# Second attention of a two-layer block on one core: eight of a unit's 64 products for maxima go over ScalarE and GpSimd, and the values' product is issued in two halves

## The chip, the cores and the metric

The kernel runs on one core of a Trainium2 chip. The core has five engines that run beside each other, each through its own list of instructions in order: TensorE (matmuls; PE in the profile), VectorE (DVE), ScalarE (ACT), GpSimd (POOL) and SyncE (SP), which issues transfers. They meet at semaphores. TensorE writes to PSUM, 128 partitions by eight banks of 512 float32 columns; VectorE and ScalarE read PSUM, and GpSimd works on SBUF. The metric is the time of one execution in microseconds (us).

## The reference

Four sequences of 1024 tokens, 128 channels each, pass two layers. Each layer is an attention and a feed-forward part with modulated layer norms around them. The change is in the second layer's attention:

```python
attn = jnp.einsum('bhqd,bhkd->bhqk', q, k) * scale      # 16 heads of 8 channels
attn = jax.nn.softmax(attn, axis=-1)
out = jnp.einsum('bhqk,bhkd->bhqd', attn, v)
```

So for each of 4 sequences and 16 heads there are 1024 x 1024 scores. A softmax is safe only when the largest score of a query has been taken off before the exponential, so a maximum over 1024 keys is needed for each query.

## The kernel before

The first attention, its experts, the projections to q, k and v, and, after the second attention, routing, experts and the output are untouched, save one renamed semaphore. The second attention is cut into 16 units: a sequence and four heads, in two pairs. Each unit's scores are computed twice.

First for the maxima: `max_scores` (line 1137) makes for a pair, a tile of 128 queries, half of the keys and one head of the pair a product of 128 queries by 512 keys in one of three banks (`MAXBANKS`); 64 such products are a unit's items 0 to 63. q and k stand as sums of bfloat16 terms, so the contraction has 48 rows, and the two heads of a pair lie in rows 0 and 64 of the array and run beside each other. `reduce_item` (line 1703) takes the maximum over 512 keys on VectorE into a column of `m_2`. `join_maxima` joins both halves of the keys into `m_n`, GpSimd splits `m_n` in three bfloat16 terms (`maximum_parts`, lines 578 to 586), and TensorE puts them beside q (`max_turn`, lines 1150 and 1153: ten matmuls); ScalarE copies the result to `QM` (`max_row`, line 785).

Then for the softmax, in 32 steps for a unit. A step takes 128 keys, 512 queries and one pair: `scores` (line 1166) makes two products with the maxima taken off, in two of four banks; ScalarE takes both to an exponential in one instruction (line 802) into one of six buffers in `PB`. Every second step `values` (line 1180) multiplies the exponentials of four heads by the values and a column of ones, four float32 matmuls in four column tiles into bank 6, which adds up 16 steps (512 queries). Then ScalarE copies bank 6 to `o_sb` (line 791), TensorE turns it (`sums_turn`, line 884), and VectorE divides by the sums (`divide`, lines 1715 and 1718). `v_unit` holds the values of a unit, copied by GpSimd (line 566).

The order is written by hand. While unit u goes through its steps, two items of later units are issued in each step, 16 items ahead (`AHEAD`): item 0 of unit u + 2 at step 24 of unit u, item 16 of unit u + 1 at step 0. `count_banks` runs through that order beforehand, gives each item the bank that comes free first, and notes for each the read that has to be done first. TensorE's step is: an item, two scores, an item, and in odd steps the values' product. `max_turn` follows steps 12 and 28, `sums_turn` steps 5 and 21. 80 items stand ahead of the first step.

Of the kernel before, what the change touches and what calls it, by code (L numbers as in the profile page):

```python
# [9 lines left out]
ALU = mybir.AluOpType  # L10
# [46 lines left out]
PBUFS = 6  # L57
MAXBANKS = (4, 5, 7)
# [25 lines left out]
def adaln_two_layers(nc, io):  # L84
    ctx = ExitStack()
    with ctx:
# [64 lines left out]
        PB = R[:, KS_W + PAIRS_W // 2:KS_W + PAIRS_W // 2 + PBUFS * 2 * BLK]  # L151

# [11 lines left out]
        def part(n, dt=F32):  # L164
# [96 lines left out]
            filled_sb ident_made band_made sel_made tri_made  # L261
# [8 lines left out]
            d_maxfill d_maxread d_nmax d_nstep d_nm3 d_fill d_read d_pv d_osb d_orec  # L270
# [41 lines left out]

        def count_banks():

            fill, read, bank_of, free = {}, {}, {}, {}
            frees = {which: 0 for which in MAXBANKS}

            def take(key):
                which = min((w for w in MAXBANKS if frees[w] is not None), key=lambda w: frees[w])
                fill[key], bank_of[key], free[key], frees[which] = len(fill), which, frees[which], None  # L320

            def give(key):
                read[key] = len(read)
                frees[bank_of[key]] = read[key] + 1

            def item(u, i):
                take((u, i))
                give((u, i))
# [19 lines left out]
            return fill, read, bank_of, free  # L348

        FILL, READ, BANK, FREE = count_banks()  # L350
# [94 lines left out]
        def _(pool):  # L445
# [29 lines left out]
            for k in range(3):  # L475
# [9 lines left out]
                               pattern=[[1, P]], channel_multiplier=-1).then_inc(M["tri_made"], 1)  # L485
# [5 lines left out]

            pool.memset(minus_half[:, :], -0.5).then_inc(M["filled_sb"], 1)
# [99 lines left out]
            for pair in range(2):  # L592
                maximum_parts(0, pair)
            for u in range(1, UNITS):
                if u >= 2:
                    stage_values(u // NG, u % NG)
                for pair in range(2):
                    maximum_parts(u, pair)
# [48 lines left out]
        def _(act):  # L647
# [144 lines left out]

            def exp_unit(u):
                nxt = u < UNITS - 1
                for s in range(STEPS):
                    step = u * STEPS + s
# [12 lines left out]

            for pair in range(2):  # L810
                max_row(0, 0, pair)
            for u in range(UNITS):
# [67 lines left out]
        def _(pe):  # L880
# [245 lines left out]
            def max_scores(u, i):  # L1126
# [5 lines left out]
                if FREE[u, i]:  # L1132
                    pe.wait_ge(M["d_maxread"], FREE[u, i])
# [36 lines left out]
            def values(k):  # L1170

                u, qh, kt = k // (2 * BT), k // BT % 2, k % BT
                pe.wait_ge(M["d_read"], ring(u, 2 * k % STEPS + 1, u < UNITS - 1) + 1)
# [763 lines left out]
```

## Time and profile before

| | us |
|---|---|
| three runs: median (lowest to highest) | 1683.44 (1682.23 to 1684.09) |
| the profiled execution | 1679.3 |
| its span, first to last instruction | 1677.5 |
| products for maxima ahead of the first step | 653.5 to 707 |
| steps with products for maxima in them | 707 to 1333.5 |
| steps of the last unit without them | 1333.5 to 1380 |
| VectorE's maxima (line 1703), 1024 of them | 633.7 busy, 0.682 each |
| ScalarE's exponentials (line 802), 512 of them | 498.3 busy, 1.022 each |
| values' matmuls (line 1180), 2048 records of 1024 matmuls | 268.6 busy |

The second attention thus takes 653.5 to 1380 us of the span. A row of the profile names the engine, the line, the operation and what it writes and reads; busy times of overlapping instructions count once, so that a mean of 0.682 and a pitch below it go together. A matmul's record lasts until its result has landed, and the next can stream meanwhile, so starts say more of TensorE than its busy time.

### The profile page before, as it was taken

To read this page: it belongs to the slowest core of one execution; us is meant where nothing else is said; L and a number is where in the kernel's file an instruction comes from. 1 tells how busy PE (TensorE), PEld (TensorE's weight loads), DVE (VectorE), ACT (ScalarE), POOL (GpSimd) and SP (SyncE) were. 2 spreads that over 40 slices of the span, in tenths; PEclk is the share of its full clock that TensorE was granted. 3 is DMA by queue.
4 is the path that set the end of the run, shared out by engine and by line. 5 is a ranking of instruction groups with operands and counts; after the bars stand their busy time and mean duration, and the time that the engine had idled before them with its cause. 6 is when DMAs were issued, how large, how long until landed. Compare 5 with 4: busy or idle time off the path is not lost.

```text
span 1677.5 us, 22693 instructions
## 1 busy us (share of the span) xinstructions
PE 1440.7 (86%) x7356; PEld 616.1 (37%) x7356; DVE 1067.9 (64%) x2627; ACT 955.0 (57%) x1264; POOL 323.3 (19%) x455
## 2 busy tenths in 40 slices
PE   4776499999979997999999999999999986409992
PEld 2555255555546662122222222222222224306661
DVE  3432566655533325899999999999999706513334
ACT  1342377666644441188777777787778883204551
POOL 4001100000044431000000000000000003753552
PEclk9996599999989997599999999999999997559996
DMA  9920000000003325000000000000000010123425
GB/s 290 191 61 1 0 1 1 1 1 1 1 12 82 88 82 114 0 20 20 20 19 17 13 21 17 17 17 19 20 20 1 2 51 12 50 84 85 109 55 168
DMA packets 67565, 74.78 MB, mean 45 GB/s; under 512 B 8272, under 2 KB 54385, under 8 KB 67071
## 3 DMA queue, kind: packets, MB, share of 16 engines
q1 hardware_dynamic: 63103, 65.39, 14.5%
q0 software_dynamic: 4352, 8.02, 1.6%
q8 instruction: 56, 0.92, 0.2%
q14 instruction: 54, 0.44, 0.1%
HBM read 37.38 MB, written 36.75 MB: 44 GB/s over the span
## 4 chain that ended last, share of the span: by engine, by line
PE 54%; DVE 28%; issue 8%; POOL 4%; ACT 3%; DMA 2%; SPq 0%; DVEq 0%; POOLq 0%; ACTq 0%
DVE m L1703 22%; PE banks L1180 7%; PE banks L1137 6%; PE banks L1023 6%; PE banks L1091 5%; PE banks L1315 4%; PE banks L1323 3%; PE banks L890 3%; PE banks L891 3%; PE banks L892 3%; POOL slot_rows L619 3%; PE banks L884 3%; PE banks L1166 2%; PE banks L908 2%; PE banks L1046 1%
## 5 line engine op out<-in xcount | busy, mean ns | idle before, releaser
L1703 DVE TENSOR_REDUCE m<-banks 128x1 f32<-128x512 f32 x1024 | 633.7, 682 | 34.9 <-PE banks L1137 34.9
L802 ACT ACTIVATE shared<-banks 128x1024 f32<-128x1024 f32 x512 | 498.3, 1022 | 134.9 <-PE banks L1166 134.9
L1137 PE MATMUL banks<-shared 48*128 48x512 bf16 x1024 | 355.4, 403 | 26.9 <-DMA shared<-k_parts 10.0
L1166 PE MATMUL banks<-shared 51*128 51x512 bf16 x1024 | 277.7, 384 | 4.4 <-ACT shared L802 3.5
L1180 PE MATMUL banks<-shared,v_unit 128*9 128x512 f32 x2048 | 268.6, 596 | 0.9 <-ACT shared L802 0.5
L1137 PEld LDWEIGHTS banks<-shared 48*128 48x128 bf16 x1024 | 78.7, 94 | 430.5 <-DVE m L1703 383.1
L1581 DVE TENSOR_TENSOR shared<-shared,banks 128x512 f32<-128x512 f32 x128 | 87.9, 687 | 94.4 <-ACT shared L731 76.0
L1023 PE MATMUL banks<-shared,moe_w 128*128 128x512 f32 x288 | 146.7, 592 | 0.0
L722 ACT ACTIVATE shared<-banks 128x512 f32<-128x512 f32 x144 | 85.8, 596 | 89.2 <-PE banks L892 89.2
L872 ACT ACTIVATE shared<-banks,ffn_b 128x360 f32<-128x360 f32 x96 | 53.8, 560 | 108.4 <-PE banks L1315 107.4
L890 PE MATMUL banks<-part,up_lo 128*128 128x512 f32 x144 | 106.1, 737 | 0.0
L578 POOL TENSOR_SCALAR m<-m_n 128x16 bf16<-128x16 f32 x32 | 10.0, 312 | 483.6 <-DVE m_n L1699 483.6
L490 POOL TENSOR_TENSOR rstd<-veps,minus_half 128x4 f32<-128x4 f32 (+1 forms) x28 | 31.0, 1108 | 371.5 <-DVE veps L1368 371.5
L884 PE MATMUL banks<-ident,shared 128*128 128x128 f32 x288 | 51.8, 321 | 49.5 <-DVE shared L1372 41.7
L641 POOL DMA_INDIRECT token_rows<-shared x72 | 76.7, 1065 | 76.3 <-DVE shared L1831 58.3
L731 ACT ACTIVATE shared<-shared 128x512 f32<-128x512 f32 x128 | 80.9, 632 | 8.7
L1315 PE MATMUL banks<-shared,ffn_w 128*128 128x360 f32 x192 | 75.2, 476 | 0.7 <-DVE shared L1824 0.7
L890 PE MATMUL banks<-part,m_lo 128*128 128x512 f32 x96 | 71.5, 745 | 2.9 <-POOL part L505 2.9
L1323 PE MATMUL banks<-shared,V 128*128 128x360 f32 x192 | 73.4, 466 | 0.0
L884 PEld LDWEIGHTS banks<-ident,shared 128*128 128x128 f32 x288 | 41.2, 169 | 71.9 <-issue 41.7
L619 POOL DMA_INDIRECT slot_rows<-moe_w,shared x64 | 63.1, 986 | 18.9 <-issue 18.9
L1166 PEld LDWEIGHTS banks<-shared 51*128 51x128 bf16 x1024 | 55.3, 94 | 30.0 <-ACT shared L802 24.0
(253 smaller groups left out, 1899.5 us busy)
## 6 DMA issues: line engine op xcount, KB each, us to landing
slot_rows<-far_row SPq DMA_DIRECT2D x1, 8910.0 KB, 64.9
shared<-slot_rows SPq DMA_DIRECT2D x16, 556.9 KB, 6.5
q_parts<-shared SPq DMA_DIRECT2D x48, 128.0 KB, 2.3
k_parts<-shared SPq DMA_DIRECT2D x48, 128.0 KB, 2.3
shared<-q_parts SPq DMA_DIRECT2D x64, 96.0 KB, 2.6
shared<-k_parts SPq DMA_DIRECT2D x64, 96.0 KB, 2.7
token_rows<-zero_row SPq DMA_DIRECT2D x1, 4096.0 KB, 75.7
shared<-token_rows SPq DMA_DIRECT2D x16, 256.0 KB, 5.7
```

What stands on the lines that cost most here:

```text
L619: pool.indirect_dma_start(slot_rows, bass.IndirectOffsetOnAxis(ap=g_index.bitcast(I32)[:, 2 * t + k:2 * t + k + 1], axis=0), h_rows[:, t * ...
L802: act.activation(PB[:, p0:p0 + 2 * BLK], bank(pair_of_banks, 2), ACT.Exp, scale=SCALE1).then_inc(M["d_read"], 1)
L884: last = pe.transpose(PS[:, dst_bank * BLK + t * P:dst_bank * BLK + (t + 1) * P], tile_of(src, t), ident[:, :])
L890: pe.matmul(dst, w_lo, x_hi, start=start, stop=False)
L1023: pe.matmul(bank(6 + half), down_w[:, w], b_g[d % HELD0], start=(d == 0), stop=(d == N0 - 1))\
L1137: pe.matmul(bank(BANK[u, i]), QS[rows, q0:q0 + P], KS[rows, k0:k0 + BLK], start=True, stop=True)\
L1166: last = pe.matmul(bank(first + hh), KS[rows, k0:k0 + P], QM[rows, q0:q0 + BLK], start=True, stop=True)
L1180: last = pe.matmul(PS[32 * j:32 * j + VW, 6 * BLK:7 * BLK], v_unit[u % 2][:, (kt * G + j) * VW:(kt * G + j + 1) * VW], PB[:, p0:p0 + BLK], ...
L1315: pe.matmul(bank(2 + n % 3)[:, 0:COLS], ffn_w1[:, w], x_T[blk % 2], start=True, stop=True).then_inc(M["x_up"], 1)
L1323: pe.matmul(bank(5 + blk % 2)[:, 0:COLS], ffn_w2[:, w], x_g[n % HELD2], start=(c == 0), stop=(c == C1 - 1))\
L1581: dve.tensor_tensor(b_g[c % HELD0], f_s[c % 2], bank(4 + c % 2), ALU.mult).then_inc(M["b_hid"], 1)
L1703: dve.tensor_reduce(m_2[:, i:i + 1], bank(BANK[u, i]), AX_X, ALU.max).then_inc(M["d_maxread"], 1)
```

## The change

Of a unit's items eight, numbers 0, 2, 12, 14, 32, 34, 44 and 46, are no longer reduced by VectorE. ScalarE copies their bank to SBUF (`copy_item`, into four buffers `CB` in `moe_w`, which is free in this stage), at the start of the step that issues them, ahead of its exponential. Items 0 and 2 (12 and 14, ...) hold the same 128 queries of one head, against the two halves of the keys. GpSimd folds the two copies to 256 columns: z plus the larger of a - z and 0 is the larger of both, in three instructions, over 512 columns and then over 256 (`fold`). VectorE takes the maximum over those 256 columns 16 items after the first of the two (`SHORT`), into the first one's column; the second's column holds a very low constant from the start. A bank that was copied comes free with the copy, so `count_banks` notes `d_copied` in place of `d_maxread` there.

The values' product is issued in two halves of 256 queries, one in each step; only the first of 512 queries' eight (`kt == 0`), which clears the bank, stays whole, and the step behind it then has none. Each last half is thus one step later than the product was, and ScalarE's copies to `o_sb` move from behind the exponentials of steps 1 and 17 to behind those of steps 2 and 18.

```diff
+COPIED = (0, 12, 32, 44)
+SHORT = {begin + 16: begin for begin in COPIED}
...
+            def fold(u, begin):
...
+                pool.wait_ge(M["d_copied"], COPY[u, begin + 2] + 1)
+                for level in range(2):
+                    w = BLK >> level
+                    a, z = cb[:, 0:w], cb[:, BLK:BLK + w] if level == 0 else cb[:, w:2 * w]
+                    done = j * 6 + level * 3
+                    pool.tensor_tensor(a, a, z, ALU.subtract).then_inc(M["d_folded"], 1)
+                    pool.wait_ge(M["d_folded"], done + 1)
+                    pool.tensor_scalar(a, a, 0.0, None, ALU.max).then_inc(M["d_folded"], 1)
+                    pool.wait_ge(M["d_folded"], done + 2)
+                    pool.tensor_tensor(a, a, z, ALU.add).then_inc(M["d_folded"], 1)
...
             for u in range(1, UNITS):
                 if u >= 2:
                     stage_values(u // NG, u % NG)
-                for pair in range(2):
-                    maximum_parts(u, pair)
+                maximum_parts(u, 0)
+                fold(u, COPIED[2])
+                fold(u, COPIED[3])
+                maximum_parts(u, 1)
+                if u + 1 < UNITS:
+                    fold(u + 1, COPIED[0])
+                    fold(u + 1, COPIED[1])
...
+            def copy_item(u, i):
+                if copied_at(i) is None:
+                    return
+                act.wait_ge(M["d_maxfill"], FILL[u, i] + 1)
+                if u and i in COPIED:
+                    act.wait_ge(M["d_maxread"], READ["short", u - 1, i] + 1)
+                half = (i not in COPIED) * BLK
+                act.activation(CB[copied_at(i)][:, half:half + BLK], bank(BANK[u, i]), ACT.Copy).then_inc(M["d_copied"], 1)
...
-                    if s == 1 and u:
+                    if s == 2 and u:
                         sums_out(u - 1, 1)
-                    if s == 17:
+                    if s == 18:
                         sums_out(u, 0)
...
+                if half and kt == 0:
+                    return
+                w = BLK // 2 if kt else BLK
                 for j in range(G):
...
-                    if s % 2 and step >= 3:
-                        values((step - 3) // 2)
+                    if step >= 3:
+                        values((step - 3) // 2, 1 - s % 2)
...
             def reduce_item(u, i):
-                dve.wait_ge(M["d_maxfill"], FILL[u, i] + 1)
-                dve.tensor_reduce(m_2[:, i:i + 1], bank(BANK[u, i]), AX_X, ALU.max).then_inc(M["d_maxread"], 1)
+                if copied_at(i) is None:
...
+                if i in SHORT:
+                    begin = SHORT[i]
+                    dve.wait_ge(M["d_folded"], 6 * (u * len(COPIED) + COPIED.index(begin) + 1))
+                    dve.tensor_reduce(m_2[:, begin:begin + 1], CB[copied_at(begin)][:, 0:BLK // 2], AX_X, ALU.max)\
+                       .then_inc(M["d_maxread"], 1)
```

On TensorE two steps in the middle of a unit stood like this before: items are L1137, scores L1166, the values' product L1180.

```order
L1137 MATMUL banks<-shared 128x512 [waits d_maxread]
L1166 MATMUL banks<-shared 128x512 [waits d_read]
L1166 MATMUL banks<-shared 128x512
L1137 MATMUL banks<-shared 128x512 [waits d_maxread] x2
L1166 MATMUL banks<-shared 128x512 [waits d_read]
L1166 MATMUL banks<-shared 128x512
L1137 MATMUL banks<-shared 128x512 [waits d_maxread]
L1180 MATMUL banks<-shared,v_unit 9x512 [waits d_read]
L1180 MATMUL banks<-shared,v_unit 9x512 x3
```

Now steps 9 and 10 of a unit read as follows (items L1198, scores L1227, the values' product L1245).

```order
L1198 MATMUL banks<-shared 128x512 [waits d_maxread]
L1227 MATMUL banks<-shared 128x512 [waits d_read]
L1227 MATMUL banks<-shared 128x512
L1198 MATMUL banks<-shared 128x512 [waits d_copied]
L1245 MATMUL banks<-shared,v_unit 9x256 [waits d_read]
L1245 MATMUL banks<-shared,v_unit 9x256 x3
L1198 MATMUL banks<-shared 128x512 [waits d_maxread]
L1227 MATMUL banks<-shared 128x512 [waits d_read]
L1227 MATMUL banks<-shared 128x512
L1198 MATMUL banks<-shared 128x512 [waits d_copied]
L1245 MATMUL banks<-shared,v_unit 9x256 x4
```

Every step has four matmuls of 256 columns behind its second item, and an item that takes over a copied bank waits for ScalarE.

On ScalarE the second half of a unit's steps stood like this before: exponentials L802, QM's copy L785, the copy to o_sb L791.

```order
L802 ACTIVATE shared<-banks 128x1024 [waits d_pv,d_fill] x11
L785 ACTIVATE shared<-banks 128x1024 [waits d_fill]
L802 ACTIVATE shared<-banks 128x1024 [waits d_pv,d_fill] x5
L791 ACTIVATE o_sb<-banks 128x512 [waits d_maxread,d_pv]
```

Now steps 3 to 18 read as follows (exponentials L858, copies of items L845, QM's copy L830, o_sb L836).

```order
L858 ACTIVATE shared<-banks 128x1024 [waits d_pv,d_fill] x5
L845 ACTIVATE moe_w<-banks 128x512 [waits d_maxread,d_maxfill]
L858 ACTIVATE shared<-banks 128x1024 [waits d_pv,d_fill]
L845 ACTIVATE moe_w<-banks 128x512 [waits d_maxfill]
L858 ACTIVATE shared<-banks 128x1024 [waits d_pv,d_fill] x4
L830 ACTIVATE shared<-banks 128x1024 [waits d_fill]
L858 ACTIVATE shared<-banks 128x1024 [waits d_pv,d_fill]
L845 ACTIVATE moe_w<-banks 128x512 [waits d_maxread,d_maxfill]
L858 ACTIVATE shared<-banks 128x1024 [waits d_pv,d_fill]
L845 ACTIVATE moe_w<-banks 128x512 [waits d_maxfill]
L858 ACTIVATE shared<-banks 128x1024 [waits d_pv,d_fill] x4
L836 ACTIVATE o_sb<-banks 128x512 [waits d_maxread,d_pv]
```

Four copies stand in the eight steps around QM's copy, and none in the other eight; the table for Exp, which was loaded behind the first two copies to QM, is now loaded behind the four copies for unit 1 that follow them.

## Rows read from the trace of the kernel before

**Rows 1.** The page: the chain that ended last, by line.

```profile
DVE m L1703 22%; PE banks L1180 7%; PE banks L1137 6%; PE banks L1023 6%; PE banks L1091 5%; PE banks L1315 4%; PE banks L1323 3%; PE banks L890 3%; PE banks L891 3%; PE banks L892 3%; POOL slot_rows L619 3%; PE banks L884 3%; PE banks L1166 2%; PE banks L908 2%; PE banks L1046 1%
```

**Rows 2.** Timeline of GpSimd, two units: start, length, what, [idle before].

```profile
1007.36 0.42 POOL L566 COPY v_unit<-V 128x288 f32<-128x288 f32 x1 [9.92 <-PE banks L1180]
1016.71 0.31 POOL L578 TENSOR_SCALAR m<-m_n 128x16 bf16<-128x16 f32 x1 [8.92 <-DVE m_n L1699]
...
1018.40 0.31 POOL L586 TENSOR_SCALAR m<-m_r 128x16 bf16<-128x16 f32 x1 [0.16 <-POOL m_r L584]
...
1049.89 0.42 POOL L566 COPY v_unit<-V 128x288 f32<-128x288 f32 x1 [9.92 <-PE banks L1180]
```

**Rows 3.** Windows: length, busy (count) of five engines, PEclk, DMA share, GB/s.

```profile
653.50:707.00 53.50, 51.03 (x104) 10.08 (x104) 48.23 (x83) 3.35 (x4) 2.78 (x10) 0.50 0.22 39
...
1004.72:1047.26 42.54, 41.43 (x290) 9.39 (x286) 40.65 (x71) 34.02 (x37) 3.20 (x11) 1.00 0.06 20
```

**Rows 4.** Waits between 720 and 1300 us: total, times, longest.

```profile
PEld banks L1137 <- DVE m L1703: 316.3, 531, 0.9
...
DVE m L1703 <- PE banks L1137: 18.0, 55, 0.4
```

**Rows 5.** Timeline of TensorE, two steps.

```profile
1004.73 0.39 PE L1137 MATMUL banks<-shared 48*128 48x512 bf16 x1
...
1005.23 0.60 PE L1166 MATMUL banks<-shared 51*128 51x512 bf16 x2
1005.90 0.39 PE L1137 MATMUL banks<-shared 48*128 48x512 bf16 x1
1006.22 1.05 PE L1180 MATMUL banks<-shared,v_unit 128*9 128x512 f32 x8
1007.20 0.39 PE L1137 MATMUL banks<-shared 48*128 48x512 bf16 x1
```

**Rows 6.** Timeline of VectorE, from the first item.

```profile
654.14 19.82 DVE L1703 TENSOR_REDUCE m<-banks 128x1 f32<-128x512 f32 x33 [10.01 <-PE banks L1137]
```

**Rows 7.** Timeline of ScalarE, at four places.

```profile
724.18 1.02 ACT L785 ACTIVATE shared<-banks 128x1024 bf16<-128x1024 f32 x1
...
1005.37 1.94 ACT L802 ACTIVATE shared<-banks 128x1024 f32<-128x1024 f32 x2 [0.53 <-PE banks L1166]
...
1350.14 11.22 ACT L802 ACTIVATE shared<-banks 128x1024 f32<-128x1024 f32 x12 [0.54 <-PE banks L1166]
1361.24 0.60 ACT L791 ACTIVATE o_sb<-banks 128x512 f32<-128x512 f32 x1
1361.72 3.79 ACT L802 ACTIVATE shared<-banks 128x1024 f32<-128x1024 f32 x4
```

**Rows 8.** Timeline at a turn, and at sums with the division.

```profile
723.09 0.39 PE L1150 MATMUL banks<-shared,identb 112*128 112x512 bf16 x1
...
724.08 0.39 PE L1137 MATMUL banks<-shared 48*128 48x512 bf16 x1
...
1012.13 0.66 PE L884 MATMUL banks<-ident,o_sb 128*128 128x128 f32 x4
1012.82 0.26 DVE L1715 RECIPROCAL o_rec<-banks 128x16 f32<-128x16 f32 x1 [0.25 <-PE banks L884]
1013.32 1.28 DVE L1703 TENSOR_REDUCE m<-banks 128x1 f32<-128x512 f32 x2
```

**Rows 9.** Groups by form: busy, mean ns of one, idle before.

```profile
L548 POOL TENSOR_TENSOR shared<-shared 128x512 f32<-128x512 f32 x16 | 21.6, 1350 | 80.7 <-DVE shared L1654 80.7
L552 POOL TENSOR_TENSOR shared<-shared 128x512 bf16<-128x512 f32 x16 | 18.5, 1157 | 1.3
L550 POOL CAST shared<-shared 128x512 bf16<-128x512 f32 x16 | 9.8, 612 | 2.1
...
L1703 DVE TENSOR_REDUCE m<-banks 128x1 f32<-128x512 f32 x1024 | 633.7, 682 | 34.9 <-PE banks L1137 34.9
L1546 DVE TENSOR_REDUCE shared<-shared 128x4 f32<-128x128 f32 x8 | 2.3, 287 | 0.8
```

More of the change, by code:

```diff
@@ L151, in adaln_two_layers @@
         PB = R[:, KS_W + PAIRS_W // 2:KS_W + PAIRS_W // 2 + PBUFS * 2 * BLK]
+        CB = [moe_w[:, i * 2 * BLK:(i + 1) * 2 * BLK] for i in range(len(COPIED))]
         up_hi, up_lo = rounded("up_hi", "V9", 0, N0 * P), rounded("up_lo", "moe_w", 0, N0 * P)
@@ L347, in count_banks @@
             sums(UNITS - 1, 1)
-            return fill, read, bank_of, free
-        FILL, READ, BANK, FREE = count_banks()
+            return fill, read, bank_of, free, copy
+        FILL, READ, BANK, FREE, COPY = count_banks()
         block = ctx.enter_context(nc.Block())
@@ L490, in inverse_root @@
                 pool.tensor_tensor(rstd[:, 0:n], veps[:, 0:n], minus_half[:, 0:n], ALU.pow).then_inc(M["norm_rstd"], 1)
+            for begin in COPIED:
+                last = pool.memset(m_2[:, begin + 2:begin + 3], GONE)
             pool.memset(minus_half[:, :], -0.5).then_inc(M["filled_sb"], 1)
@@ L590, in _ @@
                 stage_values(0, g)
-            for pair in range(2):
-                maximum_parts(0, pair)
+            def fold(u, begin):
+                j = u * len(COPIED) + COPIED.index(begin)
+                cb = CB[j % len(COPIED)]
+                pool.wait_ge(M["d_copied"], COPY[u, begin + 2] + 1)
[8 more added lines that the diff above has]
+                    pool.tensor_tensor(a, a, z, ALU.add).then_inc(M["d_folded"], 1)
+                    if level == 0:
+                        pool.wait_ge(M["d_folded"], done + 3)
+            fold(0, COPIED[0])
+            fold(0, COPIED[1])
+            maximum_parts(0, 0)
+            fold(0, COPIED[2])
+            fold(0, COPIED[3])
+            maximum_parts(0, 1)
+            fold(1, COPIED[0])
+            fold(1, COPIED[1])
             for u in range(1, UNITS):
@@ L808, in exp_unit @@
                         max_row(u + 1, (u + 1) % NG, TURN_AT.index(s))
+            for i in range(UNIT_MAX):
+                copy_item(0, i)
             for pair in range(2):
                 max_row(0, 0, pair)
+            for i in range(AHEAD):
+                copy_item(1, i)
             for u in range(UNITS):
@@ L1220, in _ @@
                 unit(u)
-            values(UNITS * 2 * BT - 1)
+            values(UNITS * 2 * BT - 2, 1)
+            for half in range(2):
+                values(UNITS * 2 * BT - 1, half)
             sums_turn(UNITS - 1, 1)
```

66 lines of the change are left out of this document (42 added, 24 removed).

## The prediction

> **What bounds the kernel now.** I read the page first, then the windows, the waits, and last the timeline of single steps. On the page the reader is to see that the largest line of the chain that ended last is VectorE's maximum over a product, with 22% [rows 1]. The windows tell where: in a unit of the second attention (42.53 us, from one copy of v_unit to the next [rows 2]) VectorE is busy 40.65 us, TensorE 41.43 and ScalarE 34.02 [rows 3]. TensorE's busy time is not work at its peak, so the waits decide: between 720 and 1300 us its weight loads for the maxima waited for VectorE 531 times, 316.3 us in all, VectorE for TensorE only 18.0 us [rows 4]. So VectorE paces, but not alone. The timeline shows two steps in 2.47 us, 1004.73 to 1007.20 [rows 5]. Packed as in the stretch from 654 us, 33 maxima take 19.82 us [rows 6], so (19.82 - 0.68) / 32 = 0.598 us each, and four 2.39. The missing 0.08 is a ring through three banks: a product is ready for its maximum 0.42 us after it starts (0.39 and a semaphore), the maximum frees the bank 0.74 later (0.68 and a semaphore), the last product of the pair starts, the values' product follows 0.32 after it and holds TensorE 0.98 [rows 5]. 0.42 + 0.74 + 0.32 + 0.98 = 2.46, the measured period.
>
> **The change, part by part.** I call steps 8-15 and 24-31 of a unit copy stretches (each issues products 32-47 or 0-15, of which four are copied) and steps 0-7 and 16-23 plain stretches (16 products, none copied, two short maxima, one division). One of each makes a half unit, 21.27 us now.
>
> VectorE loses four maxima of 0.598 and gains two over 256 columns. No row has that shape; 128 columns in four groups took 0.287 and 512 took 0.682 [rows 9], so 0.29 to 0.68, and I take 0.36 as column counts divide it, less the overlap seen above. Saved: 4 x 0.598 - 2 x 0.36 = 1.67 us a half unit.
>
> ScalarE gains four copies of 512 columns. The o_sb copy has that shape: the next exponential starts 0.48 after it (1361.24 to 1361.72), I take 0.50 [rows 7]. Exponentials run at (11.22 - 1.02) / 11 = 0.93 [rows 7]. A copy stretch is then 8 x 0.93 + 4 x 0.50 + 0.93 for the copy of QM = 10.4 us of ScalarE, as long as the stretch: here ScalarE has no room left.
>
> TensorE issues the values' product in halves. The ten matmuls of a turn (2048 columns of bf16) take 0.99 us [rows 8], so 512 columns at most 0.25, more likely 0.22; of the 0.32 ahead of a values' product some 0.10 is thus not streaming, nor is about as much of the 0.98 behind. A half costs 0.10 + 0.88 / 2 = 0.54; bounds 0.49 (everything halves) and 0.65 (a third does not). A step without waits is 0.23 + 0.32 + 0.54 = 1.09 us, and two are 2.18 where two before were 0.50 + 0.23 + 0.32 + 0.98 = 2.03. On such a gap the Trainium skill speaks against the change: TensorEngine Tiling (Array Packing), section Key Properties, says that a change of the tiling mode drains TensorE, and each added half makes one change to column tiles and one back. The trace agrees with about 0.1 us for each; by the rule seven added halves would cost 7 x 0.2 = 1.4 us of TensorE a half unit where the rows above make it 7 x 0.15 = 1.1, and the sum below would be 1686 if all of the 0.3 fell on the path.
>
> GpSimd gains a fold of six instructions for each pair of copies. Two-input ones over 512 columns took 1.157 and 1.350 [rows 9]; the maximum with a constant lies between the cast's 0.612 [rows 9] and those; half widths at half to 0.6 of it. 2 x 1.16 + 0.7 + 2 x 0.68 + 0.46 + 6 x 0.1 for the waits = 5.4 us; with every instruction at 1.35 and 0.8 it is 7.1. Four are 22 us of a unit's 42. What hides a fold: it can start when the second copy is done and the m_n parts ahead of it on GpSimd are through (1016.71 to 1018.71, 2.0 us [rows 2]), and its short maximum is due 8.0 us later for the first fold of a stretch and 9.2 for the second by the schedule below. Beyond 8 us each late microsecond stops VectorE.
>
> **The schedule of a half unit**, worked from these terms in the order in which each engine issues; an exponential starts 0.64 after its scores (1004.73 to 1005.37 [rows 5, 7]), the sums' turn holds TensorE 0.6 and the division VectorE 0.5 [rows 8]. Time 0 is the first product of step 24, when VectorE still has two maxima queued. Starts of the steps: 0, 1.46 (the second product waits for a maximum's bank), 2.55, 3.63, 4.72 (1.09 each, TensorE alone), 6.79 (a turn of 0.99 [rows 8]), 7.88 (waits for QM's copy), 9.06, 10.27 (waits for the copy of product 12, which stands behind an exponential on ScalarE). The plain stretch starts with VectorE idle and ScalarE 1.3 us late: 11.70, 12.85, 13.93. At step 3 a new stall comes in. The last half of a values' product ends in step 2, so the o_sb copy was moved behind the exponential of step 2; it ends at 15.01, and the first product of the next 512 queries, still whole, waits for it from 14.49 to 15.07. Behind it on TensorE stand the products of step 4, for which VectorE idles 0.65. Then 16.05, 16.50 (no half in step 4), 18.66 (sums, division and a bank wait), 19.87, 21.12, again VectorE's pace. So a half unit goes from 21.27 to 21.12: of the 1.67 us saved 0.15 is left, since the copy stretch is held by ScalarE's 10.4 (1.3 of them end behind it) and by TensorE's 8 x 1.09 + 0.99 = 9.7, and the plain stretch by VectorE's 16 x 0.598 + 2 x 0.36 + 0.5 = 10.8, which it starts idle. What is late next is ScalarE in the one and VectorE in the other, and three banks carry little of the slack across.
>
> **The sum.** Units 0 to 14 hold 29 copy stretches with the plain ones behind them: 29 x -0.15 = -4.4 us. Ahead of them 80 products at VectorE's pace (653.5 to 707 us [rows 3]): 16 products with four copied can take 7.7 us in place of 9.57 (three banks, each held some 1.35 us: 0.74 and, at TensorE's low clock of 0.50 [rows 3], an estimated 0.39 + 0.22 for a product), the next 16 take 0.7 more; twice, and once more for unit 1's first 16: -2.3 - 1.9 = -4.2. ScalarE's table load for Exp now stands behind the last of these copies, where it lay in a wait before: +0.8. The last unit has no maxima left and runs at ScalarE's 0.93 [rows 7]; there the o_sb stall costs 0.6 twice, and the last halves 0.2: +1.4. The memsets and renamed semaphores are early on GpSimd, in its waits: 0. Sum -6.4 us. Against the profiled execution's own 1679.3 us that is 1672.9; the median of the three runs is 4.1 us above that execution, and put on it the sum gives 1683.4 - 6.4 = 1677 us, a gain of 0.4%. What a measurement of this kernel can tell from no change is about 0.2%, 3.4 us.
>
> **Rivals.**
> 1. Slack does carry, and the busiest engine sets the unit. VectorE would need 40.65 - 8 x 0.598 + 4 x 0.36 = 37.3 us a unit, ScalarE 34.02 + 8 x 0.5 = 38.0, TensorE some 37.5. At VectorE's present density, 40.65 of 42.53, that is 39.8 a unit and -2.7 x 14.5 = -39 - 2 = 1642 us. For it: exponentials have six buffers, and TensorE waits for banks now. Against: scores have two pairs of banks and maxima three, so no engine can run much over one step ahead.
> 2. Slower: the halves hold TensorE longer than 0.54. Six steps of each half unit are at TensorE's own 1.09. With x more for each half, 29 x 6x = 174x; from x = 0.04 nothing is gained, from x = 0.06 it is slower by more than 0.2%. At the bound of 0.65, x = 0.11, it is +19 - 6 = 1696 us. For it: every half adds weight loads as many as a whole, and two changes of tiling. Against: inside a whole product the second four matmuls follow at stream speed.
> 3. Slower: folds come late. At 9 us a fold, 1 us late on one fold of each half unit, it is +29 - 6 = 1706 us. The rows reach 7.1 us, so it is unlikely.
>
> **How the numbers follow.** My forecast 48%, its own range 1664 to 1688 (0.3 us a half unit either way); rival 1 21%, rival 2 24%, rival 3 and its like 7%. The range that holds eight in ten reaches from 1645 to 1699. Faster by over 0.2%: rival 1 and two thirds of my forecast, 0.53; within it: the better part of the rest, 0.17; slower: rivals 2 and 3, 0.30.
>
> **What would show it.** Right: 56 x 16 maxima over 512 and 64 short ones near 0.4 us; in a half unit VectorE idle in the copy stretch, ScalarE near 0.93 + 0.50 without gaps there; a values' half some 0.54 before the next product; a wait of the whole product for o_sb of some 0.5 us twice a unit; the pitch of v_unit's copies near 42.2 us. Wrong: a pitch under 41 (rival 1), halves of 0.6 and more (rival 2), short maxima waiting for the fold on GpSimd (rival 3), or TensorE's granted clock off the 1.00 (its higher level) that a unit has now [rows 3].

## The result, and the profile after

The changed kernel takes 1675.09 us (median of 10 runs, 1673.04 to 1679.99) beside 1681.87 us of the kernel before (10 runs, 1680.14 to 1684.09): a ratio of 0.9962, with a 95% interval of 0.9952 to 0.9973. That is 6.8 us or 0.4% faster; 1677 was predicted. The profiled execution took 1673.71 us with a span of 1672.0, 5.5 less than the span before.

The chain that ended last, by engine and then by line, is no longer led by VectorE's maxima, which were 22% of it [rows 1] and are 3% (L1774):

```profile
PE 71%; DVE 9%; issue 8%; ACT 5%; POOL 4%; DMA 2%; SPq 0%; DVEq 0%; POOLq 0%; ACTq 0%
PE banks L1245 16%; PE banks L1198 11%; PE banks L1083 5%; PE banks L1227 5%; PE banks L1151 5%; PE banks L1385 4%; PE banks L1393 3%; PE banks L950 3%; PE banks L951 3%; PE banks L952 3%; PE banks L944 3%; DVE m L1774 3%; POOL slot_rows L664 2%; PE banks L968 2%; ACT shared L858 1%
```

The waits between 720 and 1300 us (total, times, longest) say the same [rows 4]. TensorE's loads for the maxima (now L1198) waited 316.3 us for VectorE, now 124.4; VectorE waited 18.0 for TensorE, now 57.0; and a new row shows the whole values' product (L1245) waiting for o_sb once a half unit.

```profile
PEld banks L1198 <- DVE m L1774: 124.4, 260, 0.9
...
DVE m L1774 <- PE banks L1198: 57.0, 138, 0.6
ACT shared L858 <- PE banks L1227: 46.3, 81, 0.8
...
PEld banks L1198 <- ACT moe_w L845: 16.9, 56, 0.4
PE banks L1245 <- ACT o_sb L836: 15.2, 27, 0.6
```

A window as long as a unit (length, busy and count of PE, PEld, DVE, ACT, POOL, granted clock, DMA share, GB/s) shows what the edits did to the engines: VectorE 37.34 us where it had 40.65, ScalarE 37.52 for 34.02, GpSimd 28.29 for 3.20 [rows 3], at the same granted clock of 1.00. The unit itself went only from 42.53 to 42.12.

```profile
1000.00:1042.12 42.12, 40.66 (x399) 11.64 (x399) 37.34 (x66) 37.52 (x45) 28.29 (x36) 1.00 0.07 20
```

The groups of the new instructions between 720 and 1300 us (busy, mean ns of one, idle before them): a copy, a short maximum, a whole product and a half, and three of the fold's six forms.

```profile
L1245 PE MATMUL banks<-shared,v_unit 128*9 128x256 f32 x3092 | 239.5, 381 | 0.0
L620 POOL TENSOR_SCALAR moe_w<-moe_w 128x512 f32<-128x512 f32 x56 | 83.3, 1488 | 4.9
...
L618 POOL TENSOR_TENSOR moe_w<-moe_w 128x512 f32<-128x512 f32 x56 | 71.4, 1274 | 17.7 <-ACT moe_w L845 17.7
...
L845 ACT ACTIVATE moe_w<-banks 128x512 f32<-128x512 f32 x110 | 66.8, 608 | 0.0
...
L620 POOL TENSOR_SCALAR moe_w<-moe_w 128x256 f32<-128x256 f32 x55 | 46.5, 846 | 4.8
...
L1245 PE MATMUL banks<-shared,v_unit 128*9 128x512 f32 x216 | 28.2, 593 | 15.2 <-ACT o_sb L836 15.2
L1778 DVE TENSOR_REDUCE m<-moe_w 128x1 f32<-128x256 f32 x55 | 22.5, 409 | 0.0
```

Where the 5.5 us of span went, from marks that both traces have (in us; the first product for maxima, the first exponential, those of step 8 in units 1 and 14, the last copy to o_sb, the end):

| stretch | before | after | difference |
|---|---|---|---|
| start to first product for maxima | 653.52 | 654.29 | +0.8 |
| to the first exponential | 53.46 | 52.46 | -1.0 |
| to step 8 of unit 1 | 53.80 | 52.74 | -1.1 |
| 13 units, to step 8 of unit 14 | 552.94 | 547.62 | -5.3 |
| to the last copy to o_sb | 62.88 | 62.30 | -0.6 |
| to the end | 300.88 | 302.56 | +1.7 |

The first and the last row hold no code that the change touches, save one renamed semaphore. In these two kernels and the runs below, none of which changes those parts further, the first lies between 653.2 and 656.7, the last between 300.9 and 304.4: a span from one profile holds some microseconds of that kind, so the attention is compared by its own rows and kernels by their medians. The kernel before has the shortest last stretch of all, by 1.1 us; whether part of the 1.7 belongs to the change stays open. In the attention it is 8.0 us.

### The profile page after: what moved, and what is told of

Its sections match the earlier page's. It is cut to its first block, busy times and chain, and to the rows that moved or that the text cites. A ratio compares the mean times of both kernels' runs of the same rounds, so it can differ in the third digit from the quotient of the medians.

```text
span 1672.0 us, 26789 instructions
## 1 busy us (share of the span) xinstructions
PE 1428.4 (85%) x9148; PEld 652.6 (39%) x9148; DVE 1015.5 (61%) x2563; ACT 1012.4 (61%) x1392; POOL 725.6 (43%) x843
## 4 chain that ended last, share of the span: by engine, by line
PE 71%; DVE 9%; issue 8%; ACT 5%; POOL 4%; DMA 2%; SPq 0%; DVEq 0%; POOLq 0%; ACTq 0%
PE banks L1245 16%; PE banks L1198 11%; PE banks L1083 5%; PE banks L1227 5%; PE banks L1151 5%; PE banks L1385 4%; PE banks L1393 3%; PE banks L950 3%; PE banks L951 3%; PE banks L952 3%; PE banks L944 3%; DVE m L1774 3%; POOL slot_rows L664 2%; PE banks L968 2%; ACT shared L858 1%
## 5 line engine op out<-in xcount | busy, mean ns | idle before, releaser
L1774 DVE TENSOR_REDUCE m<-banks 128x1 f32<-128x512 f32 x896 | 566.2, 683 | 85.3 <-PE banks L1198 77.3
L858 ACT ACTIVATE shared<-banks 128x1024 f32<-128x1024 f32 x512 | 506.9, 1039 | 55.5 <-PE banks L1227 53.5
L1198 PE MATMUL banks<-shared 48*128 48x512 bf16 x1024 | 350.9, 403 | 18.6 <-DMA shared<-k_parts 9.9
L1245 PE MATMUL banks<-shared,v_unit 128*9 128x256 f32 (+1 forms) x3840 | 311.8, 397 | 19.0 <-ACT o_sb L836 18.5
L1227 PE MATMUL banks<-shared 51*128 51x512 bf16 x1024 | 290.1, 385 | 0.2 <-ACT shared L830 0.2
L1198 PEld LDWEIGHTS banks<-shared 48*128 48x128 bf16 x1024 | 85.8, 94 | 307.6 <-DVE m L1774 169.1
L620 POOL TENSOR_SCALAR moe_w<-moe_w 128x512 f32<-128x512 f32 (+1 forms) x128 | 149.4, 1167 | 11.2
L618 POOL TENSOR_TENSOR moe_w<-moe_w 128x512 f32<-128x512 f32 (+1 forms) x128 | 128.2, 1001 | 38.8 <-ACT moe_w L845 33.8
L622 POOL TENSOR_TENSOR moe_w<-moe_w 128x512 f32<-128x512 f32 (+1 forms) x128 | 127.6, 997 | 10.7
L1245 PEld LDWEIGHTS banks<-shared,v_unit 128*9 128x9 f32 x3840 | 58.1, 88 | 166.4 <-issue 119.1
L845 ACT ACTIVATE moe_w<-banks 128x512 f32<-128x512 f32 x128 | 77.4, 606 | 37.2 <-PE banks L1198 37.2
```

Source lines behind the costliest of these rows:

```text
L618: pool.tensor_tensor(a, a, z, ALU.subtract).then_inc(M["d_folded"], 1)
L620: pool.tensor_scalar(a, a, 0.0, None, ALU.max).then_inc(M["d_folded"], 1)
L622: pool.tensor_tensor(a, a, z, ALU.add).then_inc(M["d_folded"], 1)
L858: act.activation(PB[:, p0:p0 + 2 * BLK], bank(pair_of_banks, 2), ACT.Exp, scale=SCALE1).then_inc(M["d_read"], 1)
L1198: pe.matmul(bank(BANK[u, i]), QS[rows, q0:q0 + P], KS[rows, k0:k0 + BLK], start=True, stop=True)\
L1227: last = pe.matmul(bank(first + hh), KS[rows, k0:k0 + P], QM[rows, q0:q0 + BLK], start=True, stop=True)
```

## The experiments

Each run was timed in three rounds beside the kernel before. For all kernels one figure is read from the trace: the pitch of a half unit, from the starts of ScalarE's copies to o_sb, the first to the 29th, divided by 28. It was steady to 0.01 us in all but two of the kernels (run 7 swings by 0.08 and run 8 by 0.15 from one half unit to the next). Put side by side, with the runs numbered as below:

| half unit, us | whole product every second step | halves, first product in step 3 | halves, first product in step 4 |
|---|---|---|---|
| no copies | 21.27 (before) | 20.87 (run 1) | 20.58 (run 6) |
| four pairs where the change has them | 21.38 (run 2) | 21.06 (the change) | 20.59 (run 3) |
| four pairs spread over the stretches | 21.25 (run 9) | 20.81 (run 4) | 19.74 (run 5) |

**Run 1, halves only.** `COPIED` is empty, GpSimd's folds are gone.

```diff
-COPIED = (0, 12, 32, 44)
+COPIED = ()
```

> The changed kernel without the copies: VectorE takes all 64 maxima of a unit again, GpSimd folds nothing, the values' product stays in two halves with the o_sb copies behind steps 2 and 18. Theory (what a half unit takes is the sum of its stretches, each at its own busiest engine): halves leave TensorE at 1.09 us a step, below VectorE's 2 x 0.598 = 1.20, so a copy stretch without copies takes about 9.8 us in place of 10.3 and a plain one VectorE's 16 x 0.598 + 0.5 + 0.65 of idle at the o_sb stall = 10.7: about 20.5 us a half unit against 21.06 of the changed kernel and 21.27 before, 1682 - 28 x 0.7 = some 1662 us, faster than the changed kernel. Rival (the gain of the changed kernel comes from the maxima taken off VectorE, and the halves only cost, by their drains): 21.3 us or more a half unit, 1682 to 1690 us.

Measured: 1671.12 us, ratio 0.9937 (0.9921 to 0.9954), 20.87 us a half unit. It is faster than the changed kernel, as the theory had it, by less than it said (20.5 us and 1662). So the gain of the change comes from the halves, 0.40 us a half unit, and the copies take 0.19 of that back.

**Run 2, copies only.** The values' product and the copies to o_sb stand as before.

```diff
-                    if step >= 3:
-                        values((step - 3) // 2, 1 - s % 2)
+                    if s % 2 and step >= 3:
+                        values((step - 3) // 2)
```

> The change without the halves: eight products of a unit copied by ScalarE and folded by GpSimd, the values' product whole in every second step and the o_sb copies behind steps 1 and 17, as before. Theory (the whole product's 0.98 us on TensorE is a link of the ring through three banks, so fewer maxima on VectorE do not shorten a plain stretch, and copy stretches stay at ScalarE's 10.4): 21.0 to 21.3 us a half unit, 1675 to 1684 us, and the exponentials wait for scores as before. Rival (copies alone give the gain, since VectorE's 1.67 us a half unit come off the path): below 20.6 us a half unit, under 1665 us.

Measured: 1684.96 us, ratio 1.0019 (1.0010 to 1.0029), 21.38. The rival fell: some 1.7 us less of VectorE's work in a half unit, four maxima of 0.598 for two short ones of 0.33, made it 0.11 longer. The pitch is 0.08 above the theory's range, the time 1 us above.

**Run 3, the first product a step later.** The values' product that clears bank 6 is issued in step 4 and 20, where the change has none, in place of 3 and 19.

```diff
-                if half == 0:
+                if half == 0 and kt == 0:
+                    return
+                if half == (kt == 0):
                     pe.wait_ge(M["d_read"], ring(u, 2 * k % STEPS + 1, u < UNITS - 1) + 1)
...
-                if half and kt == 0:
-                    return
```

> The changed kernel with one move on TensorE: the first values' product of 512 queries, still whole, is issued in step 4 (20) and not in step 3 (19), so that it no longer waits for the o_sb copy. Theory (the wait of about 0.6 us stops TensorE once a half unit and leaves VectorE idle for 0.65 where VectorE paces): 20.5 us a half unit in place of 21.06, 28 x 0.5 = 14 us, about 1661 us, and a further 1 us in the last unit. Rival (ScalarE is late there anyway, and what is won is given back at the next turn or in the copy stretch): 21.0 us, 1673 to 1676 us.

Measured: 1661.69 us, ratio 0.9881 (0.9864 to 0.9897), 20.59: the theory, to 1 us. The wait for o_sb is a wait on the path; moving one product by a step takes a further 13 us off, twice what the change gave.

**Run 4, the copies spread.** Eight copies, four folds and 60 maxima as in the change, but in other places.

```diff
-COPIED = (0, 12, 32, 44)
-SHORT = {begin + 16: begin for begin in COPIED}
+COPIED = (0, 16, 32, 48)
+SHORT = {16: 0, 31: 16, 48: 32, 63: 48}
```

> The changed kernel with the copied pairs spread: products 0 and 2, 16 and 18, 32 and 34, 48 and 50 of a unit, so that each stretch of eight steps has two copies and one short maximum where copy stretches had four copies and plain ones two short maxima; the second and fourth short maximum come 15 products after their first copy. Number of copies, folds and maxima is unchanged. Theory (slack is not carried from one stretch to the next): a stretch with a turn is at most TensorE's 8 x 1.09 + 0.99 = 9.7, one without VectorE's 14 x 0.598 + 0.36 + 0.5 + 0.65 = 9.9, so 19.6 to 20.3 us a half unit, 28 x 1.1 = 31 us less than the changed kernel, 1635 to 1653 us. Rival (slack carries, the loads of a whole unit decide): those loads are the same, 21.06 us a half unit, 1672 to 1678 us.

Measured: 1669.85 us, ratio 0.9927 (0.9910 to 0.9944), 20.81. Neither: 0.25 us a half unit where 0.8 to 1.5 was expected. What ate it stands in the waits between 720 and 1300 us. The copies of steps 0 and 1, 16 and 17 now lie right ahead of ScalarE's copy to o_sb, the product that needs it waits 0.9 us in place of 0.6, and VectorE waits for products up to 1.2 us:

```profile
DVE m L1774 <- PE banks L1198: 52.8, 56, 1.2
...
PE banks L1245 <- ACT o_sb L836: 25.0, 28, 0.9
```

**Run 5, spread and a step later.** The edits of runs 3 and 4 together; in `values`, and in the table:

```diff
+                if half == 0 and kt == 0:
+                    return
...
+COPIED = (0, 16, 32, 48)
```

> Copied pairs spread over the four stretches and the whole values' product a step later, both together. In the run with spread pairs alone TensorE waited for o_sb 25.0 us in all between 720 and 1300 us, 28 times. Theory (the two edits take away waits at different places and add up): 20.81 - 0.47 = 20.34 us a half unit, about 1656 us. Rival (they take away the same microseconds): 20.6 us, 1661 to 1664 us, as with the later product alone.

Measured: 1636.47 us, ratio 0.9728 (0.9710 to 0.9745), 19.74. Twice as good as the theory that the two add up: -0.25 and -0.47 alone, -1.32 together. Of VectorE's timeline (start, length, what, count) one half unit is shown, 988.34 to 1008.08. Only one maximum has idle time noted ahead of it, 0.61 us at the turn; delays below 0.08 us don't show so, since a record lasts 0.68 and maxima in a row start every 0.60.

```profile
988.01 3.81 DVE L1775 TENSOR_REDUCE m<-banks 128x1 f32<-128x512 f32 x6
...
992.40 2.47 DVE L1775 TENSOR_REDUCE m<-banks 128x1 f32<-128x512 f32 x4
994.79 0.41 DVE L1779 TENSOR_REDUCE m<-moe_w 128x1 f32<-128x256 f32 x1
995.23 0.17 DVE L1770 TENSOR_TENSOR m_n<-m 128x16 f32<-128x16 f32 x1
995.33 5.07 DVE L1775 TENSOR_REDUCE m<-banks 128x1 f32<-128x512 f32 x8
1001.00 3.68 DVE L1775 TENSOR_REDUCE m<-banks 128x1 f32<-128x512 f32 x6 [0.61 <-PE banks L1198]
1004.60 0.41 DVE L1779 TENSOR_REDUCE m<-moe_w 128x1 f32<-128x256 f32 x1
```

The waits between 720 and 1300 us have lost the row for o_sb, and VectorE's for products went from the 52.8 us of run 4 to 17.7. That is 35 us less over 28 half units, 1.25 each, about what the pitch lost (1.07).

```profile
DVE m L1775 <- PE banks L1198: 17.7, 29, 0.7
```

Run 3, with the copies in the change's places, keeps 40.7 of the change's 57.0 us.

```profile
DVE m L1775 <- PE banks L1198: 40.7, 113, 0.6
```

So runs 4 and 5 differ because the wait for o_sb leaves VectorE without work for up to 1.2 us a half unit, and what the copies take off VectorE is lost there. That not all of it comes back without the wait, run 6 shows.

**Run 6, halves, a step later, no copies.**

```diff
-COPIED = (0, 12, 32, 44)
+COPIED = ()
...
+                if half == 0 and kt == 0:
+                    return
```

> No copies and no folds, the values' product in halves and the whole one a step later. Theory (the copies cost more than they save, 21.06 against 20.87 us a half unit with and without them, and the o_sb wait costs 0.47 whatever else runs): 20.87 - 0.47 = 20.40 us a half unit, about 1657 us, some 4 us under the same kernel with copies (1661.7). Rival (without copies VectorE's own 64 maxima are the bound of the stretch with the o_sb wait, and what TensorE wins there VectorE does not follow): 20.7 us or more, 1665 to 1671 us, so that copies become worth something once the wait is gone.

Measured: 1661.94 us, ratio 0.9879 (0.9862 to 0.9896), 20.58. Between the two: the o_sb wait gave 0.29 and not 0.47, since VectorE's own 32 maxima now pace the half unit; it waits for products only once in it, for 0.55 us (15.3 us in 28 waits). Beside this run the spread copies of run 5 gain 0.84 us a half unit, half of the 1.7 that they take off VectorE; VectorE has more gaps with them, not fewer. The windows from 900 to 1200 us show it, first of this run, then of run 5: VectorE busy for 290.27 of 300 us with ScalarE at 252.97, against 282.34 and 280.93 with the copies spread.

```profile
900.00:1200.00 300.00, 297.04 (x2894) 86.10 (x2890) 290.27 (x512) 252.97 (x262) 23.77 (x82) 1.00 0.07 20
```

```profile
900.00:1200.00 300.00, 299.69 (x3016) 87.71 (x3013) 282.34 (x501) 280.93 (x335) 215.81 (x268) 1.00 0.08 23
```

**Run 7, every copy twice.**

```diff
                 half = (i not in COPIED) * BLK
+                if COPY[u, i]:
+                    act.wait_ge(M["d_twice"], COPY[u, i])
+                act.activation(moe_w[:, 8 * BLK:9 * BLK], bank(BANK[u, i]), ACT.Copy).then_inc(M["d_twice"], 1)
```

> The changed kernel with every copy of ScalarE made twice, first into a spare place, then as now; the bank comes free after the second. Four times about 0.48 us more of ScalarE a half unit, and each copied bank is held that much longer. Theory (ScalarE and the banks that wait for it hold a copy stretch, which is why taking four maxima off VectorE won nothing there): nearly all of it shows, 1.5 to 2.0 us a half unit, 42 to 56 us, 1717 to 1731 us. Rival (ScalarE has slack in a copy stretch, TensorE holds it): below 0.8 us a half unit, under 1698 us.

Measured: 1727.84 us, ratio 1.0269 (1.0252 to 1.0287), 22.81. Of the 1.9 us of ScalarE that were added to a half unit 1.75 show. In the copy stretch as the change places it, ScalarE and the banks that it holds have no room left. TensorE's products wait for copies 61.9 us in their loads, where it was 16.9, and in run 7 also in the matmuls themselves:

```profile
PEld banks L1201 <- ACT moe_w L848: 61.9, 77, 0.9
...
PE banks L1201 <- ACT moe_w L848: 24.7, 77, 0.4
```

**Run 8, two pairs, in the plain stretches.** Run 3's kernel with another table:

```diff
+COPIED = (16, 48)
+SHORT = {31: 16, 63: 48}
```

> Whole values' product a step later, and only two pairs of a unit copied, products 16 and 18, 48 and 50, in the plain stretches, where VectorE paces; the copy stretches have no copies any more. Theory (a copy pays where VectorE is the bound and costs where ScalarE or TensorE is): between 19.9 and 20.3 us a half unit, under both the kernel with four pairs spread and the one without copies; 1645 to 1656 us. Rival (every copy costs by its place in ScalarE's order, wherever it stands): above the kernel without copies and below the one with four pairs.

Measured: 1662.83 us, ratio 0.9875 (0.9856 to 0.9894), 20.62 (20.54 and 20.69). Both expectations missed. VectorE lost 0.87 us of work a half unit (two maxima of 0.598 for one short one of 0.33, from its start to that of the next) and won nothing: at the copies it now runs dry. On its timeline the last of the seven maxima in the first row below and the first of the four in the second start 1.09 us apart, and the one behind 0.84, in place of 0.60: 0.73 of the 0.87 are idle there.

```profile
1017.58 4.30 DVE L1763 TENSOR_REDUCE m<-banks 128x1 f32<-128x512 f32 x7 [0.55 <-PE banks L1186]
1022.28 2.74 DVE L1763 TENSOR_REDUCE m<-banks 128x1 f32<-128x512 f32 x4 [0.40 <-PE banks L1186]
```

**Run 9, spread, with whole products.** The placing of run 4, the values' product and o_sb as before the change.

```diff
+COPIED = (0, 16, 32, 48)
...
+                    if s % 2 and step >= 3:
+                        values((step - 3) // 2)
```

> Copied pairs spread over the four stretches, but the values' product whole in every second step and the o_sb copies behind steps 1 and 17, as before the change; here no product waits for o_sb. Theory (the whole product's hold of TensorE is a link of the ring through three banks, so no placing of the copies can pay without the halves): 21.0 to 21.4 us a half unit, 1674 to 1685 us, where the same placing with halves and without the o_sb wait made 19.74 and 1636.5. Rival (it was the even placing that paid, and the halves matter little): 20.3 us or less, under 1656 us.

Measured: 1682.29 us, ratio 1.0004 (0.9994 to 1.0014), 21.25. The theory: neither placing of the copies pays while a whole product lies between two products for maxima (0.02 us here, -0.11 in run 2).

**Run 10, the sums' turn beside the copies.** Run 5 with one edit.

```diff
-SUMS_AT = (5, 21)
+SUMS_AT = (9, 25)
```

> The kernel with spread pairs and the whole product a step later, with the turn of the sums moved from steps 5 and 21 to steps 9 and 25, the second of the two steps in which ScalarE has a copy. Theory (in those steps ScalarE needs 2 x 1.38 us and TensorE only 2 x 1.09, so the turn's 0.6 us of TensorE lies beside ScalarE, where in step 5 it made the step 1.68): 19.1 to 19.3 us a half unit in place of 19.74, 28 x 0.55 = 15 us, about 1621 us. Rival (the turn takes a bank for maxima and VectorE's 0.5 us of division with it, and costs the same wherever it stands): 19.7 us or more, 1635 us or more.

Measured: 1637.21 us, ratio 0.9737 (0.9719 to 0.9754), 19.78. The rival. By the exponentials' starts step 5 became shorter by 0.59 us, and the four steps from 25 through the turn behind step 28 longer by 0.64 together. TensorE's products for maxima show the same 0.59 on both sides: step 21 takes 1.68 us with the turn and 1.09 without, step 25 takes 1.09 without and 1.67 with it. So in both places TensorE went at the pace of a step without waits, 1.09, and there was no gap to hide a turn in.

**Run 11, two pairs, in the stretches with a turn.** The counterpart of run 8:

```diff
+COPIED = (0, 32)
+SHORT = {15: 0, 47: 32}
```

> Whole product a step later and two pairs of a unit copied, products 0 and 2, 32 and 34, in the stretches with a turn, their short maxima 15 products later in the same stretch; the plain stretches have neither. The counterpart of the run with two pairs in the plain stretches (20.62 us a half unit, no gain over 20.58 without copies), where four pairs made 19.74. Theory (a stretch gains only if it is itself relieved, and passes what it loses on: VectorE left without work at one stretch's copies goes late into the next): again no more than 0.3, 20.3 to 20.6 us a half unit, 1653 to 1663 us, so that two reliefs together are worth more than the sum of both. Rival (the plain stretch is TensorE's and could not gain, all of the 0.85 belongs to the stretch with the turn): 19.8 to 20.0 us, 1639 to 1645 us.

Measured: 1658.05 us, ratio 0.9863 (0.9846 to 0.9880), 20.43. The theory, with 0.15 gained: two pairs in either kind of stretch give nothing and 0.15 us a half unit, four pairs spread over both 0.84. That the two reliefs are worth more together is shown; by which instruction the rest of it is lost when there is only one was not settled.

**Run 12, two halves at once.** No copies; both halves follow each other in the odd step.

```diff
                 w = BLK // 2 if kt else BLK
+                for half in range(2 if kt else 1):
+                    for j in range(G):
```

> The kernel before with each values' product but the first of 512 queries cut into two halves that follow each other at once in the same odd step, no copies, o_sb copies behind steps 1 and 17. As many matmuls as with halves in every step, but no more changes between row and column tiles than before, and TensorE is held in one piece. Theory (what the halves of the change win is the shorter hold between two products for maxima, and a half's extra cost of 0.1 is its change of tiles): 21.25 to 21.5 us a half unit, 1681 to 1689 us, the hold of two halves within 0.1 of the whole's 0.98. Rival (the extra 0.1 belongs to four more weight loads, and smaller pieces are what wins): a hold of 1.08 or more with the cost seen, 21.6 us and more, or below 21.0 if the pieces win.

Measured: 1683.06 us, ratio 1.0013 (1.0003 to 1.0022), 21.30. The theory. TensorE's timeline has both forms in a row, two halves (16 records) and a whole first product (8 records), each with the product for maxima ahead of it and behind it: 1006.35 to 1007.33 and 1008.82 to 1009.80, 0.98 us both.

```profile
1006.35 1.05 PE L1232 MATMUL banks<-shared,v_unit 128*9 128x256 f32 x16
1007.33 0.39 PE L1187 MATMUL banks<-shared 48*128 48x512 bf16 x1
...
1008.82 1.05 PE L1232 MATMUL banks<-shared,v_unit 128*9 128x512 f32 x8
1009.80 0.39 PE L1187 MATMUL banks<-shared 48*128 48x512 bf16 x1
```

So cutting costs nothing by itself. Issued apart, two halves hold TensorE 2 x 0.55 (below), 0.12 more; that belongs to where they stand. What the halves win is not a shorter product but a shorter hold between two products for maxima.

## Why the prediction was right, and where it was not

The time (1677 for 1675.1) came out of a sum whose terms hit and missed, and the misses in part cancelled: in the attention 6.4 us were summed and 8.0 gained, and 2.5 were lost in stretches outside it that no term covered. That the total came so close is in part luck.

**The schedule of a half unit held.** 21.12 us was worked out, 21.06 measured. TensorE's timeline at step 3 of a unit shows the new stall and what follows it: the whole product waits 0.56 us for o_sb (0.58 predicted) and holds TensorE to 1006.35; a half follows 0.32 after its product (1007.52) and holds TensorE 0.55 (1007.84 to 1008.39; 0.54 predicted); the sums' turn takes 0.59.

```profile
1005.37 1.04 PE L1245 MATMUL banks<-shared,v_unit 128*9 128x512 f32 x8 [0.56 <-ACT o_sb L836]
1006.35 0.39 PE L1198 MATMUL banks<-shared 48*128 48x512 bf16 x1
...
1007.52 0.39 PE L1198 MATMUL banks<-shared 48*128 48x512 bf16 x1
1007.84 0.62 PE L1245 MATMUL banks<-shared,v_unit 128*9 128x256 f32 x8
1008.39 0.66 PE L944 MATMUL banks<-ident,o_sb 128*128 128x128 f32 x4
1008.98 0.39 PE L1198 MATMUL banks<-shared 48*128 48x512 bf16 x1
```

On VectorE the same half unit shows where it ran dry: 0.62 us at the stall (0.65 predicted), 0.58 at the turn, 0.49 and 0.18 at the copies behind it. In the copy stretch it is no longer the bound, as said.

```profile
1006.77 2.48 DVE L1774 TENSOR_REDUCE m<-banks 128x1 f32<-128x512 f32 x4 [0.62 <-PE banks L1198]
...
1018.56 2.09 DVE L1774 TENSOR_REDUCE m<-banks 128x1 f32<-128x512 f32 x3 [0.58 <-PE banks L1198]
1021.15 0.69 DVE L1774 TENSOR_REDUCE m<-banks 128x1 f32<-128x512 f32 x1 [0.49 <-PE banks L1198]
1022.02 0.69 DVE L1774 TENSOR_REDUCE m<-banks 128x1 f32<-128x512 f32 x1 [0.18 <-PE banks L1198]
```

Main term: -4.4 predicted for 29 half units, -6.4 measured for them, from step 8 of unit 0 to step 24 of unit 14 by the exponentials' starts (616.54, now 610.18). The 0.06 us a half unit by which the schedule was long make 1.7 of the 2.0. The first eight steps, which no term covered, gave 0.5 more.

**Whose gain it is was read wrongly.** The prediction has 0.15 left "of the 1.67 us saved" on VectorE, as if the copies won and the halves only cost. It is the other way round: halves alone -0.40, copies alone +0.11, both -0.21 (runs 1 and 2). The ring that the prediction itself had read, 0.42 + 0.74 + 0.32 + 0.98, says why. The halves take a large part of the 0.98 out of it; in run 1 steps 24 to 26 start 1.19 and 1.20 us apart, VectorE's own 2 x 0.598, so 2.39 for two steps that took 2.47, and what stops TensorE at the turn is made up for in steps of 0.90 to 1.09 behind it. The sum was made for both edits at once. The sums for each alone, made before runs 1 and 2, have the order right: 20.5 for the halves, 21.0 to 21.3 for the copies.

**Products ahead of the first step:** -4.2 and +0.8 predicted, -1.0 measured, the table load included. The step that failed is the pace of 16 products with four copied, "7.7 us in place of 9.57". The 17th product starts 8.23 us after the first where it was 9.14, 0.91 gained for 1.87. The third group of 16 gained 1.28 for 1.87, and the last with the table load lost 0.17 where 1.07 was to be gained. VectorE's timeline shows 13 maxima between 654.95 and 663.77: between the first and the second VectorE waits 0.57, beside the copies of products 0 and 2, and then starts one every 0.60 us and, around the next pair, every 0.69 to 0.78. So most of the stretch went at VectorE's pace in a row, 0.60, and what it lost, it lost beside the copies; the estimate had bounded it by the banks alone. One short maximum waits 0.42 for its fold, the only one of 64.

```profile
654.95 0.69 DVE L1774 TENSOR_REDUCE m<-banks 128x1 f32<-128x512 f32 x1 [9.96 <-PE banks L1198]
656.21 7.65 DVE L1774 TENSOR_REDUCE m<-banks 128x1 f32<-128x512 f32 x12 [0.57 <-PE banks L1198]
663.77 0.41 DVE L1778 TENSOR_REDUCE m<-moe_w 128x1 f32<-128x256 f32 x1
664.10 7.25 DVE L1774 TENSOR_REDUCE m<-banks 128x1 f32<-128x512 f32 x12
...
682.46 0.42 DVE L1778 TENSOR_REDUCE m<-moe_w 128x1 f32<-128x256 f32 x1 [0.42 <-POOL moe_w L622]
```

The run without copies agrees: run 1 has the 53.46 us of the kernel before to its first exponential, runs 2 and 3, with copies in the change's places, 52.45 where the change has 52.46.

**The tail:** +1.4 predicted for the last unit, 0.0 measured: from its first exponential to the last copy to o_sb 33.10 us before, now 33.11. (The -0.6 of the table lie ahead of that, in unit 14, 0.5 of them in the last of the 29 half units.) The stall is there, 0.64 us twice on ScalarE's timeline (the second is shown). What was left out is that the kernel before waits at nearly the same places: behind a whole product and the sums' turn ScalarE had 0.54 us without scores, ahead of 1350.14 [rows 7] and again ahead of 1366.05. These two waits went. The exponentials behind them start every 0.905 us now, where it was 0.927. Run 1, with the halves and no copies, has 33.11 in the last unit too, so the copies have no part in it.

```profile
1355.29 1.21 ACT L858 ACTIVATE shared<-banks 128x1024 f32<-128x1024 f32 x1
1357.13 11.11 ACT L858 ACTIVATE shared<-banks 128x1024 f32<-128x1024 f32 x12 [0.64 <-PE banks L1227]
```

**GpSimd's fold** was put at 5.4 us and takes 6.7, from 993.69 to the end of the last row at 1000.44, mostly because the maximum with a constant took 1.49 us over 512 columns where 0.7 was taken and 1.35 was the upper bound, and 0.85 over 256 where 0.46 was taken. The whole stays below the 7.1 given as its worst, and the 8 us that a fold has hid it: short maxima (0.41 us as a record and 0.33 to the next start, 0.36 taken) had no idle time ahead of them between 720 and 1300 us. A miss in a term that nothing waited for.

```profile
993.69 1.27 POOL L618 TENSOR_TENSOR moe_w<-moe_w 128x512 f32<-128x512 f32 x1
995.04 1.49 POOL L620 TENSOR_SCALAR moe_w<-moe_w 128x512 f32<-128x512 f32 x1
...
999.71 0.73 POOL L622 TENSOR_TENSOR moe_w<-moe_w 128x256 f32<-128x256 f32 x1
```

**The rivals.** Rival 1 (the busiest engine sets the unit, 39.8 us) is wrong for this kernel, and its number is close for another: with the copies spread and the o_sb wait gone a unit takes 39.47. So the slack was lost in two places that could be changed, the o_sb wait and the stretch with four copies. Rival 2 (halves over 0.54) fell by 0.55 measured, which its own formula prices at 1.7 us. Rival 3 (late folds) was seen once, for 0.42 us.

## What to carry to other kernels

When a change has two edits, make the sum for each alone before the one for both: here one edit was worth more than the whole change. In these runs work taken off an engine paid little while that engine ran dry somewhere else, so first remove the stalls that starve it, then spread the relief evenly over the stretches: with the halves, the same eight copies were worth -0.19, 0.0, 0.06 or 0.84 us a half unit by their place and by one wait elsewhere. Even the best case gave back only half of the work taken off, and two pairs in one kind of stretch gave 0.15 or nothing. And on an engine that works through its list in order, how long one group of instructions holds it in one piece can matter more than what the group costs.

## What the runs showed of the hardware

On GpSimd the maximum with a constant, one input, took 1.488 us over 128x512 float32, longer than a subtraction or addition of two inputs with 1.27; over 256 columns 0.85 and 0.73. The Trainium skill, GPSIMD Engine Reference, section Engine selection, has two-input operations about twice as slow as VectorE's and one-input ones at roughly line rate; by these rows this one-input operation was the slower one, while a cast from float32 to bfloat16 of 128x512, one input too, took 0.612 [rows 9].

Four float32 column-tiled products in two halves hold TensorE as long as whole when nothing stands between them (0.98 us), and 0.12 more when scores and a product for maxima do. The Trainium skill, TensorEngine Tiling (Array Packing), section Key Properties, says that a change of the tiling mode drains TensorE; that fits the 0.12, though no row shows a drain by itself.
